# History ids and user rows picked per rank on VectorE, one-hot and softmax weights in PSUM

## What was changed

- The 16 indirect gathers of history rows are gone. `prepare` multiplies the natural-order history ids by a one-hot of the rank and sums over the 16 requests (128 x 200 x 16).
- The user rows are gathered in natural order, ahead of the item rows, into a tile with the dense features; `pick_x` picks user row and dense features together per rank (92 columns in place of 28).
- The one-hot `is_at`, the softmax weights `e9`, the picked ids and the vocabulary lie in one PSUM bank, `psZ`; the bank `psY` is given up for it.
- `find_ids` makes its nine comparisons in two instructions. The masks are kept per group, not for all chunks. Large memsets of GpSimd go.

```diff
-            pool.memset(vals_all[:, :], LAST_KEY)
-            pool.memset(hist_in[:, :, :, :], 0.0)
-            pool.memset(rows_all[:, :], LAST)
-            pool.memset(hist_ids[:, G, :], LAST).then_inc(pool_zeroed, 1)
+            pool.memset(hist_in[:, :, :, :], 0.0).then_inc(pool_zeroed, 1)
...
-            pool.wait_ge(ranks_ready, 1)
-            for g in range(EARLY):
-                history(g)
+            pool.wait_ge(users_ready, 1)
+            for g in range(G):
+                rows(a["user_W"], user_ids[:, g:g + 1], x_nat[:, g, 0:D]).then_inc(side_gathered, 16)
             pool.wait_ge(ids_ready, 1)
             for g in range(G):
                 rows(a["item_W"], row_ids[:, 1, g:g + 1], x_all[:, g + 1, X_ITEM:X_ITEM + D]).then_inc(emb_gathered, 16)
-            for g in range(EARLY, G):
-                history(g)
-            for g in range(G):
-                rows(a["user_W"], row_ids[:, 0, g:g + 1], x_all[:, g + 1, X_USER:X_USER + D]).then_inc(side_gathered, 16)
...
+        is_at = psZ[:, 0:Z_E].rearrange("p (r g) -> p r g", g=G)
+        e9 = psZ[:, Z_E:Z_IDS]
+        hist_ids = psZ[:, Z_IDS:Z_VOC]
+        voc = psZ[:, Z_VOC:Z_END]
...
+                dve.tensor_tensor(hist_pick[:, :, :], hist_nat[:, :, :].rearrange("p g l -> p l g"),
+                                  is_at[:, bass.ds(g, 1), :].broadcast_to([P, L, G]), ALU.mult
+                                  ).then_inc(prep_step, 1)
+                dve.wait_ge(prep_step, step0 + 1)
+                dve.tensor_reduce(ids, hist_pick[:, :, :], AX.X, ALU.add).then_inc(prep_step, 1)
...
-                dve.tensor_tensor(dense_pick[:, :, :], dense_nat[:, :, :].rearrange("p g f -> p f g"),
-                                  is_at[:, bass.ds(g, 1), :].broadcast_to([P, FU + FI, G]), ALU.mult
+                dve.tensor_tensor(x_pick[:, :, :], x_nat[:, :, :].rearrange("p g f -> p f g"),
+                                  is_at[:, bass.ds(g, 1), :].broadcast_to([P, FN, G]), ALU.mult
                                   ).then_inc(dense_step, 1)
...
-                for k in range(NV + 1):
-                    ins = dve.tensor_scalar(hot[:, k, :], wide[:, k // NV, bass.ds(g * P, P)], vocab[:, k:k + 1],
-                                            None, ALU.is_equal)
+                dve.wait_ge(weighted, t + 2)
+                dve.wait_ge(xT_done, g * 2 + 2)
+                dve.tensor_tensor(
+                    hot[:, 0:NV, :],
+                    wide[:, 0, bass.ds(g * P, P)].rearrange("p (o n) -> p o n", o=1).broadcast_to([P, NV, P]),
+                    voc[:, 0:NV].rearrange("p (k o) -> p k o", o=1).broadcast_to([P, NV, P]), ALU.is_equal)
```

More of the change, by code:

```diff
@@ L46, in build @@
     T = G * MAXC + DEPTH
-    LAST_KEY = -(LAST + 1.0)
+    LAST_KEY = -float(LAST)
     DUMMY = 2
     NK = (G * MAXC + MAXC) * SLOTS
+    LW = MAXC * SLOTS
     NU, NI = a["user_W"].shape[0], a["item_W"].shape[0]
@@ L54, in build @@
     FU, FI = a["user_dense"].shape[1], a["item_dense"].shape[1]
+    FN = D + FU + FI
     M0, M1 = a["mW1"].shape
-    X_USER, X_ITEM, X_UD = 0, D, 2 * D
+    X_ITEM, X_USER, X_UD = 0, D, 2 * D
     M_CAT, M_UD = 2 * D, 2 * D + DC + DD
@@ L86, in build @@
         hist_nat = sb("hist_nat", [P, G, L], I32)
-        hist_ids = sb("hist_ids", [P, G + 1, L], I32)
+        hist_pick = sb("hist_pick", [P, L, G])
+        user_ids = sb("user_ids", [P, G], I32)
+        user_wrap = sb("user_wrap", [P, G])
+        user_sum = sb("user_sum", [P, G])
         raw_ids = sb("raw_ids", [P, 4, G], I32)
@@ L107, in build @@
         rank_count = sb("rank_count", [P, G])
-        place_i = sb("place_i", [P, G], I32)
-        hist_row = sb("hist_row", [P, G], I32)
-        is_at = sb("is_at", [P, G, G])
         picked = sb("picked", [P, 4, G, G])
-        dense_nat = sb("dense_nat", [P, G, FU + FI])
-        dense_pick = sb("dense_pick", [P, FU + FI, G])
+        x_nat = sb("x_nat", [P, G, FN])
+        x_pick = sb("x_pick", [P, FN, G])
         probs_pick = sb("probs_pick", [P, G, G])
@@ L132, in build @@
         key_wrap = sb("key_wrap", [P, L])
-        key_row = sb("key_row", [P, L])
         top8 = sb("top8", [P, SLOTS])
         rows_all = sb("rows_all", [P, NK], I32)
-        vals_all = sb("vals_all", [P, NK])
-        keep_all = sb("keep_all", [P, NK])
-        pen_all = sb("pen_all", [P, NK])
+        vals_two = sb("vals_two", [P, 2 * LW])
+        keep = sb("keep", [P, LW])
+        pen = sb("pen", [P, LW])
         pen_pad = sb("pen_pad", [P, L])
@@ L207, in build @@
         psM1 = psum("psM1", [P, 512])
-        psY = psum("psY", [P, 512])
+        psZ = psum("psZ", [P, 512])
+        Z_E = (G + 1) * G
+        Z_IDS = Z_E + SLOTS + 1
+        Z_VOC = Z_IDS + L
+        Z_END = Z_VOC + NV + 1
+        assert Z_END <= 512
+        is_at = psZ[:, 0:Z_E].rearrange("p (r g) -> p r g", g=G)
+        e9 = psZ[:, Z_E:Z_IDS]
+        hist_ids = psZ[:, Z_IDS:Z_VOC]
+        voc = psZ[:, Z_VOC:Z_END]
+        user_loaded = sem("user_loaded")
+        users_ready = sem("users_ready")
         ids_loaded = sem("ids_loaded")
@@ L299, in build @@
         turned = (psT, psX, psM0, psM1)
-        last_ps = (psL1, psY)
+        last_ps = psL1
         def m0_halves(last):
@@ L307, in build @@
         block = ctx.enter_context(nc.Block())
-        N_CONST, N_WEIGHT, N_DENSE, N_TABLE, N_MLP = 4, 22, 2, 3, 12
+        N_CONST, N_WEIGHT, N_DENSE, N_TABLE, N_MLP = 4, 22, 2, 3, 13
         @block.sync
@@ L319, in _ @@
             sp.dma_start(vocab[:, :], a["vocab"]).then_inc(tables_loaded, 16)
-            sp.dma_start(dense_nat[:, :, 0:FU], grouped(a["user_dense"])).then_inc(dense_loaded, 16)
-            sp.dma_start(dense_nat[:, :, FU:FU + FI], grouped(a["item_dense"])).then_inc(dense_loaded, 16)
+            sp.dma_start(x_nat[:, :, D:D + FU], grouped(a["user_dense"])).then_inc(dense_loaded, 16)
+            sp.dma_start(x_nat[:, :, D + FU:FN], grouped(a["item_dense"])).then_inc(dense_loaded, 16)
+            for p in range(DEPTH):
+                sp.wait_ge(sorted_, p + 1)
+                sp.dma_start(idx[p][:, :], rows_all[:, p * SLOTS:(p + 1) * SLOTS]).then_inc(idx_loaded[p], 16)
             sp.wait_ge(slots_ready, 3)
@@ L325, in _ @@
             rounds = sp.snap((total + (DEPTH - 1)) // DEPTH)
-            for p in range(DEPTH):
-                sp.wait_ge(sorted_, p + 1)
-                sp.dma_start(idx[p][:, :], rows_all[:, p * SLOTS:(p + 1) * SLOTS]).then_inc(idx_loaded[p], 16)
             with sp.Fori(0, rounds) as i:
@@ L409, in _ @@
             for k, name in enumerate(("user_id", "item_id", "item_category", "item_dur_bkt")):
-                act.dma_start(raw_ids[:, k, :], a[name].rearrange("(p g) -> p g", g=G)).then_inc(ids_loaded, 16)
+                act.dma_start(raw_ids[:, k, :], a[name].rearrange("(p g) -> p g", g=G)
+                              ).then_inc(ids_loaded if k else user_loaded, 16)
             act.wait_ge(zeroed, 1)
@@ L439, in _ @@
             mlp_loads = [(mw_cd[k * CD:k * CD + DC + DD, :], a["mW0"][M_CAT:M_UD, :]) for k in range(3)]
-            mlp_loads += [(mw0[:, 0, :], a["mW0"][0:P, :]), (mw0[0:XB, 1, :], a["mW0"][M_UD:M_UD + XB, :])]
+            mlp_loads += [(mw0[X_ITEM:X_ITEM + D, 0, :], a["mW0"][D:P, :]),
+                          (mw0[X_USER:X_USER + D, 0, :], a["mW0"][0:D, :]), (mw0[0:XB, 1, :], a["mW0"][M_UD:M_UD + XB, :])]
             for h in range(2):
@@ L587, in _ @@
             act.activation(warm[:, :], logits[:, 0:1], ACT.Sigmoid)
+            act.wait_ge(dense_step, G * 2 + 1)
             act.activation(x_pe[:, 0:P], x_all[:, G, 0:P], ACT.Copy).then_inc(x_copied, 1)
@@ L648, in _ @@
                     pe.wait_ge(item_kept, k + 1)
-                    if k >= 2:
-                        pe.wait_ge(last_h1, k - 1)
-                    pe.matmul(last_ps[k % 2][0:D, :], w_last[:, :], itemT[0:D, k * N:(k + 1) * N],
+                    if k >= 1:
+                        pe.wait_ge(last_h1, k)
+                    pe.matmul(last_ps[0:D, :], w_last[:, :], itemT[0:D, k * N:(k + 1) * N],
                               start=True, stop=True).then_inc(last_l1, 1)
@@ L816, in _ @@
             dve.memset(x_all[:, 0, :], 0.0)
-            dve.memset(e9[:, :], 1.0)
+            dve.memset(e9, 1.0)
             dve.memset(itemT[:, G * P:(G + 1) * P], 0.0)
@@ L827, in _ @@
             dve.memset(plan[:, :], DUMMY)
+            dve.memset(vals_two[:, :], LAST_KEY)
             dve.memset(last_score[:, G:G + 1], 0.0).then_inc(zeroed, 1)
             dve.wait_ge(zeroed, 1)
+            dve.wait_ge(user_loaded, 16)
+            chain(dve.tensor_scalar(user_wrap[:, :], raw_ids[:, 0, :], 0.0, float(NU), ALU.is_lt, ALU.mult))
+            chain(dve.tensor_tensor(user_sum[:, :], user_wrap[:, :], raw_ids[:, 0, :], ALU.add))
+            dve.tensor_scalar(user_ids[:, :], user_sum[:, :], 0.0, float(NU - 1), ALU.max, ALU.min
+                              ).then_inc(users_ready, 1)
             for k in range(4):
@@ L845, in _ @@
```

(117 more changed lines are left out.)

19 lines of the change are left out of this document (6 added, 13 removed).

## The computation

```python
u_emb = user_W[user_id]; i_emb = item_W[item_id]        # 64 wide
c_emb = cat_W[item_category]; d_emb = dur_W[item_dur_bkt]
hist = hist_W[history_seq]                              # 2048 x 200 x 64
t = i_emb[:, None, :]
feat = concatenate([hist, t (broadcast), hist * t, hist - t], axis=-1)
h = relu(feat @ aW0 + ab0); h = relu(h @ aW1 + ab1)
scores = (h @ aW2 + ab2)[..., 0]
scores = where(history_seq == 0, -1e9, scores)
pooled = einsum('bl,bld->bd', softmax(scores), hist)
x = concatenate([u_emb, i_emb, c_emb, d_emb, user_dense, item_dense, pooled])
h = relu(x @ mW0 + mb0); h = relu(h @ mW1 + mb1)
return sigmoid((h @ mW2 + mb2)[..., 0])
```

## Baseline

| | |
|---|---|
| time, median of 3 runs | 1177.47 us (1176.78 to 1180.9) |
| span of the profiled execution | 1176.6 us (its time outside the profiler is not given) |
| TensorE matmul busy | 738.9 us (63%) |
| VectorE busy | 634.9 us (54%) |
| ScalarE busy | 398.8 us (34%) |
| GpSimd busy | 873.3 us (74%) |
| granted TensorE clock, mean | 0.816 |

### Profiler output for the unedited kernel

How to read it: one execution, slowest core, us unless ns; L and a number is a source line. 1 busy time by engine, 2 the same in 40 slices (tenths; PEclk the granted TensorE clock), 3 DMA queues, 4 the chain that set the end, 5 groups by cost and what they waited for, 6 DMA issues and landing times.

```text
span 1176.6 us, 15863 instructions
## 1 busy us (share of the span) xinstructions
PE 738.9 (63%) x2654; PEld 407.5 (35%) x2655; DVE 634.9 (54%) x1929; ACT 398.8 (34%) x838; POOL 873.3 (74%) x902
## 2 busy tenths in 40 slices
PE   1556566676665665766657567666666677757665
PEld 1243333334332332433324333333333343424343
DVE  7705446456464554645556464646465665646443
ACT  0213333333332333333333333333343333333333
POOL 7777777777777777777777777777777777777770
PEclk9758888888788788887788888888787887777787
DMA  7661141111111111121111111111111111111210
GB/s 113 56 27 27 26 27 26 26 27 25 27 26 26 26 26 26 27 26 27 26 27 26 26 26 26 26 26 27 26 26 26 27 25 27 26 26 26 27 26 5
DMA packets 55774, 33.70 MB, mean 29 GB/s; under 512 B 40035, under 2 KB 40983, under 8 KB 55767
## 3 DMA queue, kind: packets, MB, share of 16 engines
q0 software_dynamic: 28800, 30.40, 17.2%
q1 hardware_dynamic: 22048, 2.47, 1.6%
q10 hardware_dynamic: 4919, 0.76, 0.5%
HBM read 33.08 MB, written 0.01 MB: 28 GB/s over the span
## 4 chain that ended last, share of the span: by engine, by line
POOL 62%; issue 28%; POOLq 6%; DVE 1%; PE 1%; DMA 1%; ACT 0%; DVEq 0%; ACTq 0%; SPq 0%
POOL hist_in L352 58%; POOLq L395 5%; POOL x_all L352 2%; POOL hist_ids L352 1%; POOLq L397 1%; DMA hist_in<-in_hist_W,idx 1%; DVE scratch L835 0%; POOLq L387 0%; DVE row_count L836 0%; POOLq L391 0%; DMA hist_nat<-in_history 0%; POOLq L402 0%; PE psT L675 0%; POOLq L75 0%; POOLq L392 0%
## 5 line engine op out<-in xcount | busy, mean ns | idle before, releaser
L352 POOL DMA_INDIRECT hist_in<-in_hist_W,idx x844 | 816.9, 968 | 257.1 <-issue 255.6
L675 PE MATMUL psT<-ident,hist_pe 128*128 128x128 f32 x452 | 103.1, 369 | 297.9 <-ACT hist_pe L534 297.8
L1031 DVE TENSOR_TENSOR pT<-psT,itemT 128x512 f32<-128x512 f32 x113 | 78.1, 692 | 251.3 <-ACT hT L563 210.9
L675 PEld LDWEIGHTS psT<-ident,hist_pe 128*128 128x128 f32 x452 | 64.8, 180 | 347.9 <-ACT hist_pe L534 333.8
L746 PE MATMUL psL<-itemT,w_item 128*128 (+1 forms) x226 | 185.0, 915 | 0.0
L534 ACT ACTIVATE hist_pe<-hist_in 128x512 f32 (+1 forms) x113 | 71.0, 628 | 298.2 <-SPq L334 298.0
L752 PE MATMUL psL<-hT,w_hist 128*128 128x512 f32 x226 | 154.4, 771 | 0.0
L1045 DVE TENSOR_REDUCE rows_x<-prod 128x585 f32 x113 | 135.4, 1198 | 17.9 <-DVE prod L1040 15.5
L1040 DVE TENSOR_TENSOR prod<-rows_x,e 128x585 f32<-128x585 f32 x113 | 87.2, 772 | 90.8 <-ACT e L570 54.3
L776 PEld LDWEIGHTS psS<-w,h 128*128 128x128 f32 x448 | 101.5, 278 | 96.4 <-issue 96.4
L762 PE MATMUL psL<-h,w 128*64 128x256 f32 x448 | 73.1, 405 | 91.1 <-ACT h L553 91.1
(11 more groups left out here) (198 smaller groups left out, 763.7 us busy)
## 6 DMA issues: line engine op xcount, KB each, us to landing
hist_in<-in_hist_W,idx POOLq DMA_INDIRECT x844, 2.4
idx<-rows_all SPq DMA_DIRECT2D x116, 4.0 KB
hist_nat<-in_history SPq DMA_DIRECT2D x4, 400.0 KB, 4.6
hist_ids<-in_history,hist_row POOLq DMA_INDIRECT x16, 3.6
x_all<-in_item_W,row_ids POOLq DMA_INDIRECT x16, 5.3
x_all<-in_user_W,row_ids POOLq DMA_INDIRECT x16, 5.4
dense_nat<-in_user_dense SPq DMA_DIRECT2D x1, 200.0 KB, 6.2
mw<-in_mW ACTq DMA_DIRECT2D x1, 128.0 KB
```

Source lines behind the costliest of these rows:

```text
L352: return pool.indirect_dma_start(out=dst, out_offset=None, in_=table, in_offset=bass.IndirectOffsetOnAxis(ap=ids, axis=0))
L675: ins = pe.transpose(psT[:, q * P:(q + 1) * P], hist_pe[:, q * P:(q + 1) * P], ident[:, :])
L1031: dve.tensor_tensor(pT[:, :].rearrange("p (q n) -> p q n", q=PAIRS), psT[:, :].rearrange("p (q n) -> p q n", q=PAIRS), item, ALU.mult).the ...
```

## On the chip

The kernel now needs 3.3% less time.

The changed kernel takes 1139.07 us (median of 4 runs, 1138.67 to 1140.84), the kernel before 1177.49 us (4 runs). The ratio is 0.9673, 95% interval 0.9653 to 0.9692: 38.4 us less. The forecast was 1140 us. The profiled execution took 1138.67 us, with a span of 1136.8 us against 1176.6 us before, so 39.8 us of span have to be found.

A forecast was written before the change was run, and what follows sets the result against it. The prediction took GpSimd, with its 844 row gathers, to set the time. From 1177 us it took 31 for the earlier loop and 12 for shorter gathers, and added 6 for a stall: 1140 us, range 1118 to 1168.

The forecast's parts named there:

- the earlier start: Head of the kernel: with 16 history gathers removed and 16 user gathers moved before the ranking, the loop starts some 31 us earlier.
- GpSimd sets the time: Whole kernel: GpSimd's work is 62% of the chain of waits, its issue gaps 28%; everything else keeps up.
- the arrival of the first indices: Before the loop: VectorE has the first indices at about 44 us, with the new pick before the first sort.
- the user gathers run while GpSimd is free: Head of the kernel: user gathers run from about 5 to 25 us, before the ranking, then item gathers to 45 us.
- The freed gathers: Main loop: with weights and one-hot in PSUM, 12 us gained of about 24 us that 844 gathers exceed 0.94 us.
- The picks: VectorE, each group: history pick 11.3 us, wider x pick 5.2 us; about 14 us more after savings, under 18.6 slack.
- The stall: Early, when compute trails the gathers by all four buffers: about 6 us lost in total.
- The way to slower: VectorE: strided picks cost twice the estimate, about 28 us per group, giving about 1280 us; chance of slower 0.09.

## Looking back

### Why the prediction was right

The main cause of the 38 us is twofold and both parts are GpSimd's: its gather loop starts 26.0 us earlier, because 24 of 48 gathers no longer stand between the ranking and the loop (the 16 of history rows are gone, and 8 of the 16 of user rows begin before the ids of the ranked items are ready), and its 844 gathers take 19.8 us less, because most of VectorE's products no longer read both operands from SBUF beside them. One stall of 5.9 us is given back. The mechanism was the forecast one. That the sum came within 1 us of 1139.07 is luck in part: the earlier start brought 5.0 us less than forecast and the shorter gathers 7.8 us more. No run took apart the smaller pieces of the change (the comparisons in two instructions, the masks per group, the memsets).

- **"GpSimd sets the time" held.** Before the change a gather took 968 ns and about 0.3 us of issue, 844 times, and ScalarE waited 298 us for gathered rows. After it, the gather is 944 ns and the gaps between gathers are still about 0.3 us, all under 0.45 us but one.
- **The earlier start was forecast at 31 us and came to 26.0.** The item gathers ended at 46.6 us (45 forecast). The step that was mis-sized is the arrival of the first indices, put at about 44 us: their load was issued at 39.98 us, but GpSimd's queue passed its wait for them only at 49.0, and the gather began at 50.58. The forecast also had the user gathers run while GpSimd is free; that held for half of them, as the item ids were ready at 16.65 us and the first item gather began at 26.94, behind the user gathers. With 32 gathers put back ahead of the loop the kernel took 1159.23 us against 1139.07, so the head of the kernel is worth 20 us net of the stall that it brings.
- **The freed gathers were forecast at 12 us and came to 19.8.** The forecast counted half of what gathers had beyond 0.94 us, 24 us by its reckoning; nearly all of the 21.0 us that the trace shows went. In the trace before, 58 lengthened gathers that began beside the product of rows and weights hold 14.7 us of these 21.0 us (816.9 us less 844 times 0.943), and 5 that began beside the old pick of the dense features another 2.7. With the weights alone put back in SBUF, 12.9 us came back. That kernel took 1155.53 us, 16.5 more than the changed one; 5.9 us of its span are a later start of the loop.
- **The picks were forecast at about 14 us more per group under a slack of 18.6, and cost 12.3.** ScalarE's wait for rows fell from 298.0 to 97.9 us, 12.5 us per group: the added work went into the slack, and GpSimd stayed the limit. Without the pick of the history ids, 150.7 us of VectorE's work, the kernel took 1130.12 us, only 9.0 less.
- **The stall was forecast at 6 us, early, when compute trails by all four buffers; it was 5.9 us, in the first group.** The place and the reason held; for the size the forecast gave no working, and that it agreed is luck. With 32 gathers put back, so that the loop began at 78.0 us, there was no stall at all, with the same picks; the compute engines were also ready 8 us earlier there, and the two are not separated. Without the history pick that gap was gone, but the loop, begun 3.9 us earlier, had one of 4.98 us at its first reuse of a buffer: an early start alone can make GpSimd run out of buffers.
- **The way to slower was named too narrowly.** The forecast saw it in picks of twice the length. The nearer danger was where the one-hot lies: with the one-hot in SBUF and nothing else altered, the picks were hardly longer (5,952 ns against 5,923 for the longer product), yet the kernel took 1244.0 us, 5.6% more than before the change, as gathers that began beside them took up to 6.18 us in place of 0.94.

The Trainium skill says in "SBUF — State Buffer", section "Who interferes with whom", that a VectorE instruction with two SBUF inputs contends with a GpSimd instruction that reads SBUF, and one with at most one SBUF input, outside the two-port modes, does not. The traces agree: the mean gather is 1071 ns with the one-hot in SBUF and 944 ns with it in PSUM.

### What to carry to other kernels

Where GpSimd's gathers set the pace, look at the operands of VectorE's products, not only at their length: one operand moved to PSUM was worth 105 us here (1244.0 against 1139.07 us). Work taken off the limiting engine may be put on an engine with slack if the slack per period, here 18.6 us per group, exceeds it; check the worst burst against the buffers too. A chain of waits that names an engine for 20% of the span is no price: the run that took 150.7 us of work off that engine was under 1% shorter.

### What the runs showed of the hardware

Whether a VectorE product with both operands in SBUF holds a gather depends on which of the two starts first. In the trace before, a product of rows and weights stretched a gather that began 0.16 us after it:

```profile
515.60 0.77 DVE L1040 TENSOR_TENSOR prod<-rows_x,e 128x585 f32<-128x585 f32 x1 [0.65 <-ACT e L570]
515.76 1.42 POOL L352 DMA_INDIRECT hist_in<-in_hist_W,idx  x1 [0.30 <-issue]
```

It ended 0.81 us after the product; the gathers that were held beside a pick, with the one-hot in SBUF, ended 0.76 to 0.78 us after it. As an undisturbed gather takes 0.94 us, an estimate from these is that a gather gets some 0.15 us into its work before it is held. In line with that, gathers that began 0.64 us or later into the product of 0.77 us were not held. A product that began 0.12 us into a gather did not hold it:

```profile
505.76 0.94 POOL L352 DMA_INDIRECT hist_in<-in_hist_W,idx  x1 [0.30 <-issue]
...
505.88 0.77 DVE L1040 TENSOR_TENSOR prod<-rows_x,e 128x585 f32<-128x585 f32 x1 [0.65 <-ACT e L570]
```

VectorE hardly paid. Of the 86 products of rows and weights that began inside a gather one took 0.79 us and the others 0.77. Where the gather began within 0.04 us after the product, four times, it was not held, and the product took 0.81 to 0.84 us, as here:

```profile
155.61 0.84 DVE L1040 TENSOR_TENSOR prod<-rows_x,e 128x585 f32<-128x585 f32 x1 [0.65 <-ACT e L570]
155.65 0.94 POOL L352 DMA_INDIRECT hist_in<-in_hist_W,idx  x1 [0.30 <-issue]
```

The other surprise was the load of the first indices, 4 KB. Issued at 39.98 us, it kept GpSimd's queue waiting until 49.0 us, while the DMA engines were 92% busy between 40 and 50 us. With the one-hot in SBUF they were as busy, and the load landed 3.55 us after its issue. What sets its time stays open.
